# A selective scan: delta spread over the states by matmul instead of by DMA, and softplus in pieces

### Which function is being tuned?

```python
xz = xf @ W_in                              # M pixels x 8 tokens
xp, z = xz[..., :DIN], xz[..., DIN:]        # DIN = 64
xs = concatenate([xp, xp[:, ::-1]])
x_dbl = xs @ W_x                            # dts (2), Bs (16), Cs (16)
A = -exp(A_logs)                            # 64 x 16 states
delta = softplus(dts @ W_dt + 2 * b_dt)
def step(hst, (d_t, u_t, B_t, C_t)):
    dA = exp(d_t[:, :, None] * A)
    hst = dA * hst + (d_t * u_t)[:, :, None] * B_t[:, None, :]
    y_t = einsum('bdn,bn->bd', hst, C_t)
```

### What was edited?

Delta is no longer stored and read back. PE multiplies it by a 0/1 matrix, `w_spread`, into the bank of `dec` that has just come free, and ACT takes the exponential in that bank, in place. Only delta*u still goes by DMA, into two buffers. ACT's softplus is cut into three parts in groups 3 and 4; the gates move from group 4 to group 5, the sum over the states from slot 1 to slot 4 of group 5, and its product with du (`times_du`) to group 6. DVE's `outer_block` moves ahead of the group's first multiplication.

```diff
-        delta_s = carve(BLKS, WIDE)
-        du_s = carve(BLKS, WIDE)
+        du_s = carve(2, BLKS, WIDE)
...
# sync (DMA), a group of a tile
-                    if gi < 7 or not T.last:
-                        sp.wait_ge(exp_done, T.at(BLKS * GROUPS, BLKS * gi + BLKS))
-                        spread_delta(*((T.buf, gi + 1) if gi < 7 else (nb, 0)))
-                    if gi == 6 and not T.last:
-                        sp.wait_ge(delta_ok, T.at(1, 2))
-                        keep(0, delta, nb)
                     if gi < 6 or not T.last:
-                        sp.wait_ge(g_done, T.at(BLKS * GROUPS, BLKS * gi + 2 * BLKS))
                         if gi == 6:
-                            keep(1, du, nb)
-                            sp.wait_ge(scr_in, T.at(128, 256))
+                            sp.wait_ge(delta_ok, T.at(1, 2))
+                            keep(nb, range(2))
+                        sp.wait_ge(g_done, T.at(BLKS * GROUPS, BLKS * gi + BLKS))
+                        if gi == 6:
+                            keep(nb, range(2, QUADS))
+                            sp.wait_ge(scr_in, T.at(64, 128))
                         spread_du(*((T.buf, gi + 2) if gi < 6 else (nb, gi - 6)))
...
# tensor
+            def spread_delta(T, buf, gi, more, q, lead=False):
+                if not lead:
+                    pe.wait_ge(chain, T.at(CPER * GROUPS, CPER * (more - 1) + USED[q]))
+                mm(dec[:, q, :], w_spread[QS[q], gi % GPH, :], delta[QS[q], buf, gi // GPH, :],
+                   start=True, stop=True).then_inc(delta_mm, 1)
...
-                if (gi, slot) in ((4, 2), (4, 3)):
-                    gates(T, nb, slot - 2)
...
-                if (gi, slot) == (5, 1):
+                if (gi, slot) in ((5, 1), (5, 2)):
+                    gates(T, nb, slot - 1)
+                if (gi, slot) == (5, 4):
                     sum_states(T)
...
-                    for slot in (2, 3, 4):
-                        misc_use(T, gi, slot)
+                    misc_use(T, gi, 2)
+                    if gi == 7 and not T.last:
+                        pe.wait_ge(delta_ok, T.at(1, 2))
+                    for q in EXP_ORDER:
+                        if gi < 7 or not T.last:
+                            spread_delta(T, b if gi < 7 else nb, (gi + 1) % GROUPS, gi + 1, q)
+                        if q > 1:
+                            misc_use(T, gi, 6 - q)
...
# scalar
-            def exps(T, gi, more, q, lead=False):
-                if q == 3:
-                    act.wait_ge(delta_in, T.at(16 * GROUPS, 16 * more + 16))
-                if not lead:
-                    act.wait_ge(chain, T.at(CPER * GROUPS, CPER * (more - 1) + USED[q]))
-                fn(dec[:, q, :], delta_s[:, q, :], ACT.Exp, scale=a_neg[:, gi:gi + 1]).then_inc(exp_done, 1)
+            def exps(T, gi, more, q):
+                act.wait_ge(delta_mm, T.at(BLKS * GROUPS, BLKS * more + EXP_ORDER.index(q) + 1))
+                fn(dec[:, q, :], dec[:, q, :], ACT.Exp, scale=a_neg[:, gi:gi + 1]).then_inc(exp_done, 1)
...
-                if (gi, slot) == (4, 0):
-                    softplus(T, nb, 1)
+                if (gi, slot) in ((3, 3), (3, 4), (4, 0)):
+                    softplus(T, nb, 1, slot - 3 if slot else 2)
...
# vector, the start of a group
-                    dve.wait_ge(exp_done, T.at(BLKS * GROUPS, BLKS * gi + 3))
-                    if gi or not T.first:
-                        k.after(-1)
-                    m = k.step(tt(f[1], a[1], x[0], ALU.mult))
                     if gi or not T.first:
                         outer_block(T, gi, gi)
+                    dve.wait_ge(exp_done, T.at(BLKS * GROUPS, BLKS * gi + 3))
+                    m = k.step(tt(f[1], a[1], x[0], ALU.mult))
```

More of the change, by code:

```diff
@@ L24, in two_layer_program @@
     SMALL = 1.0 / 64
-    ARENA = 32256
+    ARENA = 31744
     BLKS = QUADS
@@ L53, in two_layer_program @@
         gather = sb("gather", [P, GPH, 32])
+        w_spread = sb("w_spread", [P, GPH, P])
         copy_b = sb("copy_b", [P, P])
@@ L110, in two_layer_program @@
         Y = carve(2, WIDE)
-        z = carve(HALVES, WIDE)
         prod = yg[:, 1, :]
         g = carve(2, BLKS, WIDE)
-        delta_s = carve(BLKS, WIDE)
-        du_s = carve(BLKS, WIDE)
+        du_s = carve(2, BLKS, WIDE)
         brep = carve(BLKS, WIDE)
@@ L118, in two_layer_program @@
         gz = carve(2, HALVES, WIDE)
-        sp_u = carve(HALVES, WIDE, at=ARENA - HALVES * WIDE)
+        tail = carve(3, WIDE)
+        sp_u, z = tail[:, 0:2, :], tail[:, 0:3:2, :]
         dt8 = sp_u[:, 0, :]
@@ L140, in two_layer_program @@
         ht = carve(2, 2, PIX)
-        assert 4 * HALVES * WIDE <= PH * PW and cursor[0] <= ARENA - HALVES * WIDE
+        assert 4 * HALVES * WIDE <= PH * PW and cursor[0] <= ARENA - 3 * WIDE
         acc = xt[:, 0, :, :].rearrange("p c n -> p (c n)")
@@ L163, in two_layer_program @@
         misc_free = sem("misc_free")
-        delta_in = sem("delta_in")
-        du_in = sem("du_in")
+        delta_mm = sem("delta_mm")
+        du_in = [sem("du_in0"), sem("du_in1")]
         scr_in = sem("scr_in")
@@ L220, in two_layer_program @@
         xpair = w["x_pair"].rearrange("b (c p) h w -> b p c (h w)", p=P)
-        scr = nc.dram_tensor("scr", (2, 2, HALVES, 32, QUADS, WIDE), F32, kind="Internal").ap()
+        scr = nc.dram_tensor("scr", (2, HALVES, 32, QUADS, WIDE), F32, kind="Internal").ap()
         outv = out.rearrange("b (c p) h w -> b p c (h w)", p=P)
@@ L295, in two_layer_program @@
         WEIGHTS = ((a_neg, "A_logs"), (w_in_x, "W_in_x"), (w_in_z, "W_in_z"), (w_dts, "W_dts"), (w_dt, "W_dt"),
-                   (w_bc, "W_BC"), (w_out, "W_out"), (w_flip, "W_flip"), (ds, "Ds"), (bdt2, "b_dt"), (w_cb, "W_CB"), (half32, "half32"), (eye, "ident"), (gather, "gather"),
+                   (w_bc, "W_BC"), (w_out, "W_out"), (w_flip, "W_flip"), (ds, "Ds"), (bdt2, "b_dt"), (w_cb, "W_CB"), (half32, "half32"), (eye, "ident"), (gather, "gather"), (w_spread, "spread"),
                    (copy_b, "copy_b"), (copy_c, "copy_c"), (ident, "ident"), (same64, "same64"), (gn0, "gn"),
@@ L314, in load, with keep @@
                 sp.dma_start(xt[:, k, :, :], images[image, :, :, px]).then_inc(x_in[k], 16)
[L316 to L329, removed]
+            def keep(buf, quads=range(QUADS)):
+                for q in quads:
+                    sp.dma_start(scr[buf, :, :, q, :].rearrange("h d c -> d h c"),
+                                 du[32 * q:32 * q + 32, buf, :, :]).then_inc(scr_in, 16)
             def spread_du(buf, gi):
-                spread(1, du_s, buf, gi, du_in)
+                rows = scr[buf, gi // GPH, D8 * (gi % GPH):D8 * (gi % GPH) + D8, :, :].rearrange("d q c -> d (q c)")
+                sp.dma_start(du_s[:, gi % 2, :, :].rearrange("p q c -> p (q c)"),
+                             rows.unsqueeze(0).broadcast_to((P // D8, D8, BLKS * WIDE))).then_inc(du_in[gi % 2], 16)
             def lead(T):
                 sp.wait_ge(delta_ok, T.at(1, 1))
-                keep(0, delta, 0)
-                keep(1, du, 0)
+                keep(0)
             def first_spreads(T):
-                sp.wait_ge(scr_in, T.at(128, 128))
-                spread_delta(0, 0)
+                sp.wait_ge(scr_in, T.at(64, 64))
                 spread_du(0, 0)
-                sp.wait_ge(g_done, T.at(BLKS * GROUPS, BLKS))
                 spread_du(0, 1)
@@ L350, in tile_steps @@
                     if gi == 0 and not (isinstance(t, int) and t >= TILES - 2):
-                        sp.wait_ge(misc_full, T.at(PER, (2 * PER if T.first else PER + 8) + LEAD))
+                        sp.wait_ge(misc_full, T.at(PER, (2 * PER if T.first else PER + 9) + LEAD))
                         load(image, t + 2, T.buf)
-                    if gi < 7 or not T.last:
-                        sp.wait_ge(exp_done, T.at(BLKS * GROUPS, BLKS * gi + BLKS))
-                        spread_delta(*((T.buf, gi + 1) if gi < 7 else (nb, 0)))
-                    if gi == 6 and not T.last:
-                        sp.wait_ge(delta_ok, T.at(1, 2))
-                        keep(0, delta, nb)
                     if gi < 6 or not T.last:
-                        sp.wait_ge(g_done, T.at(BLKS * GROUPS, BLKS * gi + 2 * BLKS))
                         if gi == 6:
-                            keep(1, du, nb)
-                            sp.wait_ge(scr_in, T.at(128, 256))
+                            sp.wait_ge(delta_ok, T.at(1, 2))
[4 more added lines that the diff above has]
+                            sp.wait_ge(scr_in, T.at(64, 128))
                         spread_du(*((T.buf, gi + 2) if gi < 6 else (nb, gi - 6)))
@@ L420, in products @@
             def products(T, gi, more, b_free):
-                pool.wait_ge(du_in, T.at(16 * GROUPS, 16 * more + 16))
+                pool.wait_ge(du_in[gi % 2], T.at(8 * GROUPS, 16 * (more // 2) + 16))
                 for q in range(BLKS):
@@ L424, in products @@
```

(50 more changed lines are left out.)

### What does the profiler show before the change?

The page is one execution under the profiler, slowest core; times in us unless marked ns, Lnnn a source line. Parts: engine busy times, 40 slices in busy tenths (PEclk is TensorE's granted clock), DMA queues, the critical chain, the costliest instruction groups (busy, mean ns, idle before and its releaser), DMA issues. The chain is left out here.

```text
span 10127.7 us, 74745 instructions
## 1 busy us (share of the span) xinstructions
PE 6371.9 (63%) x13744; PEld 2064.5 (20%) x13744; DVE 7614.1 (75%) x11580; ACT 3382.0 (33%) x4767; POOL 5230.0 (52%) x4102
## 2 busy tenths in 40 slices
PE   4555555699555555569955555556995555555699
PEld 1111111244111111124411111112441111111244
DVE  6888888843688888884268888888427888888842
ACT  3333333212433343321243334332124333433212
POOL 5777777300577777720057777772005777777200
PEclk6656665799665656589965665658996555556899
DMA  5667766300567676620056776662006666666200
GB/s 139 156 160 164 162 158 159 83 8 15 135 156 165 161 162 155 164 75 8 15 139 157 163 163 160 157 163 71 8 15 143 160 162 163 158 160 160 65 8 17
DMA packets 221289, 1213.70 MB, mean 120 GB/s; under 512 B 27680, under 2 KB 46504, under 8 KB 87848
## 3 DMA queue, kind: packets, MB, share of 16 engines
q1 hardware_dynamic: 220968, 1210.64, 50.5%
HBM read 1126.65 MB, written 83.89 MB: 120 GB/s over the span
## 5 line engine op out<-in xcount | busy, mean ns | idle before, releaser
L425 POOL TENSOR_TENSOR arena<-arena 128x512 f32<-128x512 f32 x2048 | 2680.2, 1340 | 2928.2 <-DMA arena<-scr 2915.6
L417 POOL TENSOR_TENSOR arena<-arena 128x512 f32<-128x512 f32 x2048 | 2567.4, 1268 | 1281.8 <-DVE arena L1172 620.3
L846 ACT ACTIVATE p_six<-arena,a_neg 128x512 f32<-128x512 f32 x2048 | 1351.9, 684 | 2455.9 <-DMA arena<-scr 889.9
L510 PE MATMUL p_y<-arena,gather 128*32 128x512 f32 x4096 | 870.9, 938 | 1318.2 <-POOL arena L417 1318.2
L492 PE MATMUL p_misc<-arena,copy_b 32*128 32x512 f32 x512 | 529.4, 1135 | 822.1 <-DVE arena L1160 691.0
L1190 DVE TENSOR_TENSOR p_six<-p_six,arena 128x512 f32<-128x512 f32 x512 | 355.8, 695 | 812.3 <-ACT p_six L846 711.1
L492 PE MATMUL p_misc<-arena,copy_c 32*128 32x512 f32 x512 | 529.8, 1136 | 247.4 <-ACT arena L831 247.4
L507 PE MATMUL p_y<-arena,skip 128*128 128x512 f32 x256 | 242.3, 1049 | 615.2 <-POOL arena L417 615.2
L1413 DVE TENSOR_TENSOR arena<-arena,img 128x512 f32<-128x512 f32 x64 | 44.1, 692 | 735.8 <-ACT arena L1001 735.8
L831 ACT ACTIVATE arena<-p_misc 128x512 f32<-128x512 f32 x512 | 304.4, 595 | 833.6 <-PE p_misc L492 644.9
L687 PE MATMUL p_six<-arena,wx 128*128 (+1 forms) x1152 | 500.9, 592 | 3.4 <-ACT arena L975 2.6
(11 more groups left out here) (161 smaller groups left out, 12405.2 us busy)
## 6 DMA issues: line engine op xcount, KB each, us to landing
arena<-scr SPq DMA_DIRECT2D x1024, 1024.0 KB, 7.1
scr<-arena SPq DMA_DIRECT2D x512, 128.0 KB, 2.5
xt<-in_x_pair SPq DMA_DIRECT2D x64, 256.0 KB, 7.0
arena<-in_x SPq DMA_DIRECT2D x4, 4096.0 KB, 12.6
out<-arena SPq DMA_DIRECT2D x32, 512.0 KB, 2.8
wx<-in_block SPq DMA_DIRECT2D x8, 1920.0 KB, 10.3
c_dsc<-in_dsc SPq DMA_DIRECT2D x1, 768.0 KB
wx<-in_block SPq DMA_DIRECT2D x4, 192.0 KB, 2.4
```

Source lines behind the costliest of these rows:

```text
L417: nc.gpsimd.tensor_tensor(S[:, gi % 2, q, :], S[:, gi % 2, q, :], crep[:, buf, q, :], ALU.mult).then_inc(w_ready, 1)
L425: nc.gpsimd.tensor_tensor(g[:, gi % 2, q, :], du_s[:, q, :], brep[:, q, :], ALU.mult).then_inc(g_done, 1)
L510: i = mm(p_y[QS[q], :], gather[:, gi % GPH, :], S[:, gi % 2, q, :], start=False, stop=gi % GPH == GPH - 1)
L846: fn(dec[:, q, :], delta_s[:, q, :], ACT.Exp, scale=a_neg[:, gi:gi + 1]).then_inc(exp_done, 1)
```

### What were the times without the change?

| | before |
|---|---|
| median of 3 runs | 10123.01 us (10122.56 to 10132.81) |
| the profiled execution | 10129.52 us, span 10127.7 us |
| DVE busy | 7614.1 us (75%) |
| PE busy | 6371.9 us (63%) |
| POOL busy | 5230.0 us (52%) |
| ACT busy | 3382.0 us (33%) |
| bytes moved by the main DMA queue | 1210.64 MB |

### Faster or slower?

About level: a run takes 0.4% more time than it did.

The changed kernel takes 10170.27 us (median of 6 runs, 10166.88 to 10172.01) against 10127.95 us (10122.56 to 10132.81): ratio 1.004, 95% interval 1.0029 to 1.0051. It is slower by 0.4%, where 9800 us was forecast. The profiled execution has a span of 10170.2 us.

What follows compares the result with a forecast made beforehand. VectorE was taken to set the pace, busy 1061 of 1200 us. 10123 - 600 (transfers) - 100 (softplus, gates) + 435 (new stalls) = 9858 us, taken as 9800 for more clock; range 9480 to 10150.

Steps and rivals of the forecast that it cites:

- the clock: TensorE in the scan: nearly without gaps, it should be granted more clock, though not always; 9858 us was lowered to 9800.
- the 0.3 us of stall charged to each of the six groups 0 to 5: New VectorE stall from delta matmuls between a bank's last use and its exponential: 0.3 us in each group but 6 and 7.
- the sum's 9858: Whole kernel: 10123 us less 600 and 100 of gains, plus 435 of new stalls, before allowing for more clock.
- That the transfers would no longer be waited for: Delta transfers removed and the other transfer's buffer doubled, so neither should be waited for.
- 600 of the 711 us: VectorE's waits for exponentials before a group's first operation: about 600 us would go if nothing replaced the delta transfers.
- this side work 100 us: ScalarE: softplus and the gates no longer crowd one group, worth some 100 us beyond the 600.
- Its two gains together, 700: Sum of 600 us from transfers no longer waited for and 100 us from softplus and gates spread out.
- The stall of 5 us a tile charged to groups 6 and 7: New VectorE stall of 2.5 us in each of groups 6 and 7, where repeats, a gather and spreads queue on TensorE.
- 18.5 us of matmuls in a row: TensorE in groups 6 and 7: 8 x 2.07 + 1.94 us at half clock, against 11 to 13 for VectorE.
- the 0.6 worked out for the half clock: Stall per group at half clock: matmul, exponential and hand-over need 3.1 us, against 2.5 us of remaining VectorE operations.

### Why was the prediction wrong?

**Main cause.** The wait of VectorE at the head of a group was not removed. TensorE now stands between the last use of a decay bank and its exponential, with matmuls of 2.07 us at the half clock, and it took back what the transfers gave: ahead of groups 0 and 1 the stall fell from 3.7 to 1.0 us a tile, ahead of groups 3, 4, 6 and 7 it rose from 0.2 to 5.5, and ahead of groups 2 and 5 it went from 7.1 to 5.4. All together it is 11.0 us of a 112.6 us tile before and 11.9 of 114.5 after; over the program 711 us of waiting for exponentials became 726. When the delta matmuls issued in groups 0 to 5 ran over all 128 rows (another sum, the same columns), with nothing else changed, the granted clock in the scan went from 0.61 to 0.73, the stalls ahead of groups 1 to 5 from 7.1 to 1.6 us a tile and the time from 10170 to 9864.8 us. When all were cut to half their columns, which leaves half of the decays uncomputed, the time was 9953.5 us.

**The step that failed** is the clock, and with it the 0.3 us of stall charged to each of the six groups 0 to 5. The prediction expected a busier TensorE to be granted more clock. Busy time rose from 52% to 81% of the scan and the clock stayed at 0.61; the six stalls (ahead of groups 1 to 6) came to 7.4 us a tile and not 1.8, 5.6 us or some 360 us over 64 tiles, about the whole distance from 9800 to 10170. With the wide matmuls, at a clock of 0.73, the stalls ahead of groups 1 to 5 were 0.3 us each on average, as charged. That the run's 9864.8 us come so near to the sum's 9858 is luck in part, since terms left out of the sum work both ways (below).

Raising the rows of all delta matmuls from 32 to 128, at 80% busy, lifted the clock to 0.74. The Trainium skill's page "TensorE: Matmul & The Clock Gate", section on the HAM clock gate, lets the clock follow how busy the engine has been; here busy time by the profile did not decide it. Whether it is the rows or the other values that come with them was not tried apart. The 128 rows helped only where no overlap was at stake: with all delta matmuls wide, the time rose to 10376.7 us, because in groups 6 and 7 a delta matmul no longer ran beside a repeat on other rows.

**That the transfers would no longer be waited for: right.** DMA's share fell from 0.70 to 0.34, ScalarE waits for none of them in the scan any more, and VectorE waits for a product that GpSimd makes from one only at an image's start. **That this was worth 600 of the 711 us: more than twice too much.** Only the stalls ahead of groups 0 and 1 were the transfers', 3.7 us a tile, some 275 us over the program. Ahead of group 5 it was ScalarE's own work: softplus and the gates, 14 us in a row with five table loads, 275 us; ahead of group 2 it was the output projection in front in TensorE's and ScalarE's queues (the transfer had landed at least 0.6 us earlier), some 150 us, and there 1.89 of 2.50 us a tile are still left. The prediction gave this side work 100 us. Its two gains together, 700, are near the 711 us that there were to be had, but most of these had another author.

**The stall of 5 us a tile charged to groups 6 and 7: right in size (ahead of groups 7 and 0, 3.74 + 0.77 = 4.5 us), wrong in reason.** It was put down to 18.5 us of matmuls in a row; but repeats and delta matmuls overlap, and with half the columns the stall was as long (3.70). In group 6 TensorE waits for VectorE's product with du, which the change had moved into that group, where it ends 4 us after the first multiplication, and which holds the only side bank until then; the repeats that need the bank stand in front of the delta matmuls. With that product moved to the group's start, the stall fell to 0.83 us and the time to 10016.8 us.

**Why the 0.3 us was missed in some groups only.** The stalls measured 0.2 to 0.3 us ahead of groups 1, 3 and 6, less than the 0.6 worked out for the half clock, but 1.89, 1.27 and 3.52 us ahead of groups 2, 4 and 5. In front of the delta matmuls there stand other uses of TensorE in its in-order queue, the two-matmul projection of 3.78 us above all. With the last piece of side work of each group moved behind the delta matmul of bank 1, the stall ahead of group 5 fell to 0.21 us, but the whole gained only 108 us, as VectorE then waited 1.3 us for the projection itself and its softplus steps grew by 1.2.

**Left out: what the order of VectorE costs and gives.** The sum moved ahead of the first multiplication puts operations that depend on each other next to each other: the first multiplication is followed 0.73 us later instead of 0.60, and so is the last one of the group before. A group that nothing stalls takes 11.50 us (groups 1 and 3, with all delta matmuls wide) for 11.22 before, some 145 us over 512 groups. With the sum put back, the part of a tile that is neither such a stall nor a softplus step took 92.3 us, for 95.1 in the changed kernel and 91.9 before. Yet the kernel then took 386 us more (10556.1 us), since the sum came after the wait and no longer in it: the stalls grew from 11.9 to 18.9 us a tile.

**Two gains that were not in the sum.** The softplus steps of VectorE take 7.5 us a tile after, 9.6 before. In group 5 before, POOL and DVE worked at once (each line from the timeline before, a POOL line of four products and a DVE one), and then the same DVE step after, with POOL idle:

```profile
1166.74 7.36 POOL L425 TENSOR_TENSOR arena<-arena 128x512 f32<-128x512 f32 x4
1169.08 1.69 DVE L1129 SCALAR_TENSOR_TENSOR arena<-arena 128x1024 f32<-128x1024 f32 x1
```

```profile
1169.77 1.21 DVE L1134 SCALAR_TENSOR_TENSOR arena<-arena 128x1024 f32<-128x1024 f32 x1
```

Apart, they take 1.24 us a product and 1.21 us a step; together 1.84 and 1.69. This gain of 2.1 us a tile, some 127 us over the 60 tiles that have these steps, rests on POOL being late: with half the columns, where POOL worked beside the first steps, they took 8.8 us, and with the sum put back 9.6. It was given back in part, 1.1 to 1.3 us a tile, in each of the four runs in which the stall ahead of group 5 shrank. The Trainium skill's page "SBUF — State Buffer", section "Who interferes with whom", says that a DVE instruction with two SBUF inputs contends with a GpSimd instruction that reads SBUF; these lines agree. The other gain stands at an image's start, where VectorE's first wait fell from 22.9 to 14.0 us in the second image, and by 8.6 to 9.9 us in the other three.

**The sum, set right**, for a middle tile: stalls ahead of the first multiplications +0.9, softplus steps -2.1, an idle time ahead of the moved sum of group 0 +0.8 (2.1 us in five tiles of 14; what ends it the profile does not tell), and +2.3 that is left for the new order, where eight groups at 0.28 us give 2.2: +1.9 us. In the second image the fourteen middle tiles take 28 us more, the first tile 7 less and the last 1 less, so the scan is 20.2 us longer (1802.2 for 1782.0). The stretch between scans is some 10 us shorter. Four times +10 us make the measured +42.

### What carries over to other kernels?

When a transfer is replaced by an operation on another engine, the new operation stands in the chain from the release of its buffer to its use: cost it at the clock that the stretch has today, and count everything ahead of it in that engine's in-order queue, with what each of those waits for. Split a stall by its place in the loop before calling it the transfer's: here only a third of it was the transfer's, and the rest was side work in front of the exponentials. Whether a transfer made a stall is seen by when it landed. A move of one small operation can shift who holds a single bank: moving a 1.2 us product forward by some 3 us was worth 153 us.

### What was not expected of the hardware?

- The granted clock in the scan stood at 0.61 with TensorE 52% and 81% busy, and at 0.74 with 80% busy when the added matmuls used 128 rows instead of 32 (and other values with them).
- Two matmuls of 32 rows on different blocks of rows ran side by side (starts 10 ns apart, 1.22 us each), so their busy times do not add up to time in the queue.
- VectorE's steps of two SBUF inputs over 1024 elements took 1.21 us with GpSimd idle and 1.69 beside it, even where GpSimd worked for a third of the step only. A scalar step took 0.72 us with GpSimd mostly idle and 1.41 beside it in the kernel before, but from 0.7 to 1.8 us beside it in the other runs.
